# A two-block graph network on one core: five program blocks left without GpSimd's queue drain, and one square root moved

### What is the reference?

```python
edge_index = jnp.stack([src, dst])
x = x + _L0_gnn_ref(_layernorm(x), edge_index, W, att_src, att_dst, bias)      # attention over the edges, 4 heads
x = x + _L0_ffn_ref(_layernorm(x)[None], W1, b1, Wg, bg, Wd, bd)[0]            # gelu, then one of 8 experts for each node
x = x + _L1_gnn_ref(_layernorm(x), W, b, src, dst)                             # mean-like sum over the edges, relu, norm
x = x + _L1_ffn_ref(_layernorm(x)[None], Wr, br, W1, b1, ..., Wo, bo)[0]       # 8 experts of three products, weighted by a softmax
```

### What was edited?

```diff
-    ROOT_AT = (0, 0, 3, 8, 13, 18)
+    ROOT_AT = (0, 1, 3, 8, 13, 18)
...
-        with ExitStack() as c1, nc.Block() as block:
+        with ExitStack() as c1, nc.Block(no_gpsimd_drain=True) as block:
             s1 = allocator(c1)
             Gs = [G, G1]
...
-        with ExitStack() as c1, nc.Block() as block:
+        with ExitStack() as c1, nc.Block(no_gpsimd_drain=True) as block:
             s1 = allocator(c1)
             XH = Wf[0:PT, 0:NT * (TW + 1)].rearrange("p (t n) -> p t n", n=TW + 1)
...
-        with ExitStack() as c2, nc.Block() as block:
+        with ExitStack() as c2, nc.Block(no_gpsimd_drain=True) as block:
...
-        with ExitStack() as c3, nc.Block() as block:
+        with ExitStack() as c3, nc.Block(no_gpsimd_drain=True) as block:
             s3 = allocator(c3)
             W1g = s3("W1g", [128, KC, C])
...
-        with ExitStack() as c3, nc.Block() as block:
+        with ExitStack() as c3, nc.Block(no_gpsimd_drain=True) as block:
             s3 = allocator(c3)
             W1g = s3("W1g_g", [128, KC, C])
```

### What did one profiled run look like?

One profiled execution on the slowest core, in us unless ns is written; L12 is line 12 of the kernel. 1 busy time (PEld: TensorE's weight loads), 2 busy tenths in 40 slices (PEclk: granted clock), 3 DMA queues, 4 the chain that ended last, 5 costly groups with the idle time before them and its releaser, 6 DMA issues. The chain is left out here.

```text
span 1630.1 us, 21902 instructions
## 1 busy us (share of the span) xinstructions
PE 1379.7 (85%) x7238; PEld 1107.3 (68%) x7239; DVE 776.1 (48%) x2146; ACT 690.0 (42%) x1398; POOL 992.7 (61%) x993
## 2 busy tenths in 40 slices
PE   4438888888988887788891399999999999999997
PEld 3326666666666765676781288877888888888886
DVE  5436556655666655445553234444434443344221
ACT  5414434444354434342330055554434544444342
POOL 1077777777777777144563777677776766667100
PEclk7858888889888988899996599999999999999999
DMA  4377777665665555347751333333432333233100
GB/s 130 100 205 220 226 235 226 194 166 159 164 166 156 162 163 143 97 132 234 244 180 28 112 107 101 91 99 108 111 103 75 110 93 91 78 106 97 40 7 8
DMA packets 113680, 214.61 MB, mean 132 GB/s; under 512 B 36021, under 2 KB 74149, under 8 KB 113521
## 3 DMA queue, kind: packets, MB, share of 16 engines
q0 software_dynamic: 55296, 134.85, 29.6%
q1 hardware_dynamic: 57279, 77.53, 15.5%
q10 hardware_dynamic: 978, 0.66, 0.2%
HBM read 177.97 MB, written 37.36 MB: 132 GB/s over the span
## 5 line engine op out<-in xcount | busy, mean ns | idle before, releaser
L2362 POOL DMA_INDIRECT G<-table,src_all x425 | 447.3, 1052 | 198.7 <-issue 147.6
L934 POOL DMA_INDIRECT G<-table,src_all x425 | 408.1, 960 | 146.1 <-issue 125.8
L1137 PE MATMUL bank<-G,L 128*125 128x261 f32 x900 | 214.3, 388 | 16.2 <-DVE G L1325 16.2
L2395 ACT ACTIVATE h<-bank,bns 128x250 f32<-128x250 f32 (+1 forms) x240 | 112.8, 521 | 231.0 <-PE bank L2486 231.0
L1137 PEld LDWEIGHTS bank<-G,L 128*125 128x125 f32 x900 | 166.4, 189 | 49.5 <-DVE G L1325 17.8
L2486 PE MATMUL bank<-xF,L 128*128 128x250 f32 (+1 forms) x960 | 194.3, 346 | 1.0 <-ACT h L2395 1.0
L2508 PE MATMUL bank<-L,h 128*125 128x256 f32 x800 | 193.2, 380 | 0.0
L2497 PE MATMUL bank<-h,L 128*128 128x250 f32 (+1 forms) x960 | 192.4, 343 | 0.0
L2486 PEld LDWEIGHTS bank<-xF,L 128*128 128x128 f32 x960 | 163.6, 194 | 20.3 <-issue 3.7
L2497 PEld LDWEIGHTS bank<-h,L 128*128 128x128 f32 x960 | 160.2, 192 | 15.1 <-issue 1.7
L2604 DVE SCALAR_TENSOR_TENSOR ot<-bank,wgt,ot 125x256 f32<-125x256 f32 x200 | 89.2, 479 | 166.6 <-PE bank L2508 166.3
(11 more groups left out here) (297 smaller groups left out, 1769.2 us busy)
## 6 DMA issues: line engine op xcount, KB each, us to landing
G<-sorted_rows SPq DMA_DIRECT2D x32, 642.0 KB, 4.3
G<-table,src_all POOLq DMA_INDIRECT x850, 2.8
L<-dst SPq DMA_DIRECT2D x25, 531.2 KB
Wd<-in_L_ffn_Wd_dram SPq DMA_DIRECT2D x8, 1024.0 KB, 19.2
sorted_rows<-L SPq DMA_DIRECT2D x9, 642.0 KB, 14.6
L<-in_L_ffn_W_dram SPq DMA_DIRECT2D x16, 256.0 KB
table<-Wd SPq DMA_DIRECT2D x25, 127.0 KB
G<-table SPq DMA_DIRECT2D x25, 127.0 KB
```

What stands on the lines that cost most here:

```text
L934: pool.indirect_dma_start(Gs[b][:, j, 0:TW], None, table0, bass.IndirectOffsetOnAxis(src_all[:, d, j:j + 1], 0))\
L1137: m = pe.matmul(acc[0:PT, 0:TW + 1], OHs[b][0:rows_of, j, PW:MW], Gs[b][0:rows_of, j, 0:TW + 1], start=(j == 0), stop=(j == ALL - 1))
L2362: pool.indirect_dma_start(rows_of(t, j), None, table1, bass.IndirectOffsetOnAxis(src_all[:, t, j:j + 1], 0))\
L2395: m = act.activation(h1[q % 2][:, k, 0:n], bank1[:, k * 2 * PT:k * 2 * PT + n], ACT.Relu, bias=bns[:, 1, e, k:k + 1], scale=bns[:, 0, e, k ...
```

### What were the times without the change?

| what | value |
| --- | --- |
| time, median of 3 runs | 1631.99 us (1629.83 to 1635.83) |
| the profiled execution's own time | 1631.89 us |
| its span in the profile | 1630.1 us |
| mean granted TensorE clock | 0.903 of full speed |
| busy: TensorE, VectorE, ScalarE, GpSimd | 1379.7, 776.1, 690.0, 992.7 us |
| chain that ended last, by engine | TensorE 34%, GpSimd 4%, DMA 2%, VectorE 2% |
| last scatter of block one issued | 869.68 us |
| first gather of block four | 891.81 us |
| last write of the output issued | 1620.44 us |

### What did the forecast say?

At each block's end all engines wait for the last of five drains, so a removed drain gains what it outlasted the second-latest engine by. 6.8 + 0.5 = 7.3 us, from 1632.0 to 1624.7 us, range 1619.5 to 1630.0 us.

### Faster or slower?

The kernel needs nearly the same time, 0.37% less.

| | before | after |
| --- | --- | --- |
| time, median of 5 runs each | 1631.99 us (1627.53 to 1635.83) | 1624.27 us (1621.39 to 1625.21) |
| profiled execution's own time, and its span | 1631.89, 1630.1 us | 1624.88, 1623.1 us |
| mean granted TensorE clock | 0.903 | 0.905 |

The ratio is 0.9963, with a 95% interval of 0.9947 to 0.9978. The medians lie 7.7 us apart, the two spans 7.0 us.

A forecast was written before the change was run, and what follows sets the result against it.

The forecast's parts named there:

- The barrier falls at SyncE's arrival, 6.8 us earlier, and the gain passes whole: End of block one: without GpSimd's 10.1 us drain the barrier comes 6.8 us earlier, and the whole gain passes on.
- Blocks two and three end with other engines, so nothing is to gain there: Ends of blocks two and three: TensorE (884.2 us) and SyncE (890.3 us) come last, not GpSimd, so no gain.
- Block four's drain, though the longest, and block five's give nothing: Ends of blocks four and five: the 21.6 us drain ends 101 us before SyncE, and TensorE ends block five; no gain.
- The moved root is worth 0.5 us: Opening: first tile normalised without waiting for the second chunk's variances; of ScalarE's 1.77 us idle, about 0.5 us is kept.
- The drain does work on the queue that the next gathers must then do: Counter-case at block four: gathers pay back all 10.1 us where the block waits for GpSimd, giving about 1635 us.

### Why was the prediction right in its sum and wrong in one of its steps?

The prediction was 1624.7 us; the kernel took 1624.27 us. As a ratio that is 0.9955 predicted and 0.9963 measured (0.9947 to 0.9978). That the time itself was met within 0.4 us is in part luck: the kernel before had medians of 1631.99, 1628.51 and 1630.38 us in three sets of runs.

The main cause of the outcome: GpSimd's drain of its descriptor queue after block one's last scatters, which held the other four engines at the barrier for 6.9 us after the next-latest engine, SyncE, had arrived. With the change the barrier comes 0.3 us after SyncE. Between SyncE's drain in block one and the barrier ahead of block four 11.3 us pass instead of 18.3 us, 7.0 us less, and this is shown by itself: with the drains of the first three blocks left out, and nothing else changed, the kernel took 0.9954 of its time before (interval 0.9941 to 0.9968), as the full change did beside it (0.9959, 0.9944 to 0.9974).

Point by point:

- "The barrier falls at SyncE's arrival, 6.8 us earlier, and the gain passes whole." The size was right: 6.6 us at this barrier and 7.0 us with the two that follow (6.7 us with only the first three drains left out, and 5.7 us in a second profile of the full change). That it passed whole was right as well: block four, up to SyncE's drain, took 731.4 us, where it took 732.8 us.
- "Blocks two and three end with other engines, so nothing is to gain there." This step was wrong. It went by who came last in the kernel before, where GpSimd's drain in block two took 0.13 us. That drain was short only because block one's drain had done the work. With the flag on block one alone, block two's drain took 8.24 us, its barrier waited until 882.9 us for it, the stretch took 19.1 us, and the kernel's ratio was 1.0019 (1.0004 to 1.0034): no gain. With the flag on blocks two to five and not on one, nothing was gained either (1.0017, 1.0000 to 1.0035; the stretch 18.3 us). So the flags of blocks one to three belong together and are not a step of 6.8 us and two of nothing. The sum came out right because the change sets all of them. What block three's flag is worth in this no run shows. An estimate: in the kernel before GpSimd came to its drain there 0.8 us behind the barrier of block two (884.4 to 885.2 us); in the kernel after, where that barrier falls at 879.2 us, a drain of 8.2 us would end near 888.2 us, 3.3 us behind SyncE (884.9 us), so that only about half of the 7 us would be gained.
- "Block four's drain, though the longest, and block five's give nothing." Right. With these two put back, the profile had the 21.6 us drain again, ending over 100 us before it was needed, and no time was lost.
- "The moved root is worth 0.5 us." Not shown. The chain of the opening, up to GpSimd's maximum over partitions, got some 1.4 us shorter. But the first gather waits for SyncE's row of 25 table writes, which the prediction didn't look at: it takes 26 us with the root in either place. The first gather came 0.6 us earlier than in the kernel before, and the start of that row differs by up to 0.9 us between kernels with the root in one place (46.2 to 47.1 us), so the 0.6 us may be spread. In the time of the whole nothing is seen: moved alone, the root had a ratio of 1.0003 (0.9986 to 1.0019). Something may also be lost later: in the three profiles with the root moved, TensorE's clock fell to 1.2 GHz for about 3.4 us near 765 us, and block one ran 783.1 to 786.8 us from its first gather to its last scatter, against 781.9 to 784.5 us in five without. Whether the root causes this isn't settled.
- "The drain does work on the queue that the next gathers must then do." The gathers did not pay for it: the first three of block four took 1.1, 2.1 and 2.0 us before and after, and the block as a whole was no longer. The fear was right in kind: the work can be put off onto somebody. But it falls to the next drain, not to the next gather.

What stays open is what the drain does in its 8.2 us. It isn't a wait for transfers: with GpSimd made to wait for their landing first, the drain still took 8.16 us from there.

### What carries over to other kernels?

A drain at a barrier is worth what it outlasts the second-latest engine by, and it shows in no busy time. Where the profile calls the idle time "issue", look under the source line of the block. Work that waits to be done once is paid at the first place that asks for it, so a short row beside a long one of the same kind doesn't say what it would cost if the long one went; take all of them away up to a point where another engine is late by more than that work takes, or expect the cost to move. And ask of each term who else holds the place it leads to, as SyncE held the first gather.

### What did the runs show of the hardware?

- GpSimd's queue drain took 8.2 us after block one's indirect DMAs, whether it is counted from the end of the last one's instruction (8.2 us), began after the transfers had landed (8.16 us) or began one block later (8.24 us), and 0.13 us or less when a drain had been made since the last indirect DMA. In block four, after gathers, 6.6 us passed between the last instruction's end (1515.72 + 0.95 = 1516.67 us) and the drain's end (1501.7 + 21.6 = 1523.3 us).
- Leaving drains out did not hurt 425 later gathers: they took a mean of 1050 ns, before 1052 ns.
- The five barriers fell 0.2 to 0.3 us after the start of the last engine's drain in the kernel after, and 0.1 to 0.2 us after it in the kernel before (in block one after the end of GpSimd's drain).
- A block whose work every engine skips isn't free: block two took 5.1 to 6.4 us from barrier to barrier wherever GpSimd's drain in it was short or left out.
